# Fused attention and int8-style FFN on eight cores: staging of the transposed y, order of the raw weight loads, and a pause in GpSimd's first chain of weight sums

**Profiler page.** The page is one execution under the profiler, slowest core; times in us unless marked ns, Lnnn a source line. Parts: engine busy times, 40 slices in busy tenths (PEclk is TensorE's granted clock), DMA queues, the critical chain, the costliest instruction groups (busy, mean ns, idle before and its releaser), DMA issues.

```text
span 1400.5 us, 23209 instructions; the slowest of 8 cores (1378.5 to 1400.5 us)
## 1 busy us (share of the span) xinstructions
PE 1359.0 (97%) x7112; PEld 691.5 (49%) x7112; DVE 878.7 (63%) x1389; ACT 357.5 (26%) x643; POOL 596.0 (43%) x509
## 2 busy tenths in 40 slices
PE   6999999999999999899998999999999999999998
PEld 2476555554564444445554555444444444444443
DVE  0476655445665465656765676756767677777775
ACT  1133222212221111233332334134334112222221
POOL 5004522224321121987889689289999100000000
PEclk9999999999999999999999999999999999999999
DMA  9953954479988998799999978446763896666662
GB/s 138 163 107 73 173 130 112 104 140 195 215 173 186 188 246 133 137 162 170 164 176 149 170 187 178 95 102 177 192 140 106 247 281 187 204 205 199 202 205 79
DMA packets 229864, 230.63 MB, mean 165 GB/s; under 512 B 104432, under 2 KB 191984, under 8 KB 228720
## 3 DMA queue, kind: packets, MB, share of 16 engines
q1 hardware_dynamic: 208144, 158.37, 44.4%
q0 software_dynamic: 21600, 70.79, 30.9%
HBM read 178.52 MB, written 84.15 MB: 188 GB/s over the span
## 4 chain that ended last, share of the span: by engine, by line
PE 85%; DMA 10%; DVE 2%; SPq 1%; issue 1%; POOL 0%; ACT 0%; DVEq 0%; POOLq 0%; ACTq 0%
PE PS L570 31%; PE PS L711 18%; PE PS L522 8%; PE PS L546 7%; PE PS L443 6%; PE PS L435 6%; PE PS L589 4%; PE PS L426 4%; DMA hdram<-hsa 3%; DMA wrow<-wgu 1%; DMA hb<-hdram 1%; DMA wk<-wkt 1%; DMA ytd<-yz 1%; DMA xr<-x 1%; SPq L1547 1%
## 5 line engine op out<-in xcount | busy, mean ns | idle before, releaser
L570 PE MATMUL PS<-ys,w_x 128*128 128x428 bf16 (+1 forms) x1008 | 209.1, 356 | 0.0
L570 PE MATMUL PS<-yraw,wrow 128*128 128x428 bf16 (+1 forms) x672 | 141.3, 358 | 6.2 <-DVE yraw L948 6.2
L570 PEld LDWEIGHTS PS<-ys,w_x 128*128 128x128 bf16 x1008 | 98.2, 97 | 97.2 <-issue 1.1
L522 PE MATMUL PS<-xT,qT 128*128 128x512 bf16 (+3 forms) x640 | 126.1, 350 | 0.0
L808 ACT ACTIVATE sa<-PS 128x428 f32<-128x428 f32 x144 | 71.5, 530 | 201.5 <-PE PS L570 109.0
L546 PE MATMUL PS<-v,ET 128*128 128x512 bf16 x544 | 122.3, 379 | 0.1
L1105 DVE TENSOR_TENSOR hsa<-PS,sa 128x428 bf16<-128x428 f32 x144 | 82.5, 597 | 59.0 <-ACT sa L808 27.2
L570 PE MATMUL PS<-ys,w_r 128*128 128x428 bf16 (+1 forms) x504 | 111.8, 357 | 0.0
L570 PEld LDWEIGHTS PS<-yraw,wrow 128*128 128x128 bf16 x672 | 65.8, 98 | 71.6 <-issue 8.5
L1053 DVE TENSOR_REDUCE nmax<-PS 128x1 f32<-128x128 f32 (+15 forms) x32 | 41.3, 1291 | 90.8 <-PE PS L522 90.8
L589 PE MATMUL PS<-yraw,wrow 128*128 128x428 bf16 (+1 forms) x432 | 85.3, 360 | 3.1 <-DMA wrow<-wgu 3.1
(11 more groups left out here) (149 smaller groups left out, 2259.0 us busy)
## 6 DMA issues: line engine op xcount, KB each, us to landing
wrow<-wgu POOLq DMA_DIRECT2D x54, 512.0 KB, 10.0
hb<-hdram SPq DMA_DIRECT2D x16, 1536.0 KB, 9.7
xr<-x SPq DMA_DIRECT2D x32, 512.0 KB, 5.0
ydram<-xr SPq DMA_DIRECT2D x32, 512.0 KB, 6.1
xd<-ydram SPq DMA_DIRECT2D x32, 512.0 KB, 7.3
out<-xd SPq DMA_DIRECT2D x31, 512.0 KB, 3.0
hdram<-hsa SPq DMA_DIRECT2D x120, 107.0 KB, 7.4
wdx<-wst POOLq DMA_DIRECT2D x12, 896.0 KB, 7.1
```

What stands on the lines that cost most here:

```text
L522: mm = e.matmul(bank(c, w), q[:, dc, j * P:(j + 1) * P], xT[(4 * s + c) % NXT][:, dc, 0:w], start=dc == 0, stop=dc == ND - 1)
L570: mm = e.matmul(bank(k, t), wt[:, h, dc, :], y[:, dc, :], start=start and dc == 0, stop=dc == 3, skip_group_check=not start)
```

**Timings so far.**

| | us |
|---|---|
| time, median of 3 runs | 1415.9 |
| lowest and highest | 1393.68, 1417.42 |
| the profiled execution | 1402.06 |
| its span on the slowest core (core 2) | 1400.5 |
| spans of the eight cores | 1378.5 to 1400.5 |
| TensorE busy | 1359.0 (97%) |
| VectorE, GpSimd, ScalarE busy | 878.7, 596.0, 357.5 |

**Task.**

```python
def attn(x, Wq, Wk, Wv, Wo):                 # x: (16, 2048, 1024) float32
    q, k, v = x @ Wq, x @ Wk, x @ Wv         # all 1024 x 1024
    s = where(causal, q @ k.T, -inf) / 32
    return (softmax(s) @ v) @ Wo

def ffn(x, w_gate, w_up, w_down):            # int32 weights, hidden size 3072
    g = x @ (w_gate / 127).T
    u = x @ (w_up / 127).T
    return (silu(g) * u) @ (w_down / 127).T

x = layernorm(x + attn(x, ...))              # called y in the kernel
x = layernorm(x + ffn(x, ...))
```

**Modification.**

- The group-2 pieces of y go through two staging tiles in turn instead of one, and a piece is stored to DRAM one iteration after its transpose (`keep_piece(2, it - 2)`). The transpose is issued behind the first store of h of the iteration rather than ahead of it. Two slots of h move to other addresses, and one sum of group 2's y gets a wait for the store out of the slot that it now shares.
- The group-1 pieces are transposed in units 14 to 24 in a row (before: 13 to 17 and 20 to 25). In each unit the load of x is issued ahead of the transposes of y, and the store of the last staged piece at the head of the unit.
- GpSimd issues the raw weights of weight group 1 before the scale of the last two y tiles, not after it.
- Where the iteration before was plain (weight groups 2 and 11), GpSimd's chain stops after three sums until both in-place sums of y are done. Before, it went on, with waits that came at the fourth and the eighth sum. For weight group 2 the two loads of down weights (`load_wst`) go behind the loads of the next raw weights.
- The load of h for down block 1 is issued earlier in the last iteration.

```diff
-STAGE_UNITS = (13, 14, 15, 16, 17, 20, 21, 22, 23, 24, 25)
+STAGE_UNIT = 14
...
-    yz = [at(f"yz{i}", o * KB, [P, ND, P], BF16) for i, o in enumerate((204, 204, 116))]
+    yz = [at(f"yz{i}", o * KB, [P, ND, P], BF16) for i, o in enumerate((204, 116, 12))]
...
     HSA = [at(f"hsa{i}", o, [P, 428], BF16) for i, o in
-           enumerate((12 * KB, 13 * KB, 93 * KB, 148 * KB + 256, 148 * KB + 256 + 864, 182 * KB, 183 * KB, 206 * KB))]
+           enumerate((165 * KB, 206 * KB + 896, 93 * KB, 148 * KB + 256, 148 * KB + 256 + 864, 182 * KB, 183 * KB, 206 * KB))]
...
             elif op == 8:
                 e.wait_ge(dve_y, base + 8)
+                if g == 2:
+                    e.wait_ge(h_out[0], stored(G_OUT * N_A + 1, 0))
                 e.tensor_tensor(y31, p1, y13r, ALU.subtract).then_inc(dve_y, 1)
...
+        e.wait_ge(et_in[et_buf(NU - 1)], et_loads(NU - 1))
+        load_w(1)
+        load_w3(1)
         norm_scale(NU - 2)
         attended(NU - 2)
         norm_scale(NU - 1)
         attended(NU - 1)
-        e.wait_ge(et_in[et_buf(NU - 1)], et_loads(NU - 1))
-        load_w(1)
-        load_w3(1)
...
             for op in range(3):
                 w_sum(k, op)
-            if wst_too:
+            if plain(before):
+                e.wait_ge(dve_y, Y_DONE[2 * (k > 2)] - (k > 2))
+            elif wst_too:
                 load_wst(n)
             w_sum(k, 3)
-            if plain(before):
-                e.wait_ge(dve_y, Y_DONE[2 * (k > 2)] - 1)
-            for op in (4, 5):
-                w_sum(k, op)
+            w_sum(k, 4)
+            w_sum(k, 5)
             if k + 1 < KW and not plain(before):
                 e.wait_ge(pe_gu, pe_done(before, "d3a", 1))
                 load_w3(k + 1)
             w_sum(k, 6)
-            if wst_too:
-                load_wst(n + 1)
             if plain(before):
                 e.wait_ge(dve_y, Y_DONE[2 * (k > 2)])
+            elif wst_too:
+                load_wst(n + 1)
             w_sum(k, 7)
             w_sum(k, 8)
             if plain(before):
                 e.wait_ge(pe_gu, pe_done(before, "x31", 1))
                 load_w(k + 1)
                 load_w3(k + 1)
+                if wst_too:
+                    load_wst(n)
+                    load_wst(n + 1)
...
         def turn_piece(g, n):
-            r = PIECE[g] + n
+            r, m = PIECE[g] + n, staged(g, n)
             e.wait_ge(yb_out[x_slot(r)], x_uses(r))
-            if staged(g, n):
-                e.wait_ge(yz_out, staged(g, n))
-            e.dma_start_transpose(yz[g][:], ybf_dram.ap()[r * P:(r + 1) * P, :]).then_inc(yz_in, 16)
+            if g == 1 and n:
+                e.wait_ge(yz_out, 16 * m)
+            elif g == 2:
+                e.wait_ge(yz_out, 16 * (m - 1))
+            e.dma_start_transpose(yz[0 if g == 1 else 1 + n % 2][:], ybf_dram.ap()[r * P:(r + 1) * P, :]
+                                  ).then_inc(yz_in[m % 2], 16)
...
         for u in range(NU):
+            if 0 < u - STAGE_UNIT <= PIECES[1]:
+                keep_piece(1, u - STAGE_UNIT - 1)
             transpose(u)
...
             if u >= NXR:
                 store_y(u - NXR)
+            if NXR <= u < NU - 3:
+                load_x(u)
             if LEAD <= u < GSTEPS:
                 y_piece(u - LEAD)
             if u == GSTEPS - 2:
                 y_piece(PIECES[0] - 1)
-            if u - 1 in STAGE_UNITS:
-                keep_piece(1, STAGE_UNITS.index(u - 1))
-            if u in STAGE_UNITS:
-                turn_piece(1, STAGE_UNITS.index(u))
-            if NXR <= u < NU - 3:
-                load_x(u)
+            if 0 <= u - STAGE_UNIT < PIECES[1]:
+                turn_piece(1, u - STAGE_UNIT)
...
+            store_h(it, o[0])
             if 1 <= it <= PIECES[2]:
                 turn_piece(2, it - 1)
-            store_h(it, o[0])
...
             store_h(it, o[3])
-            if 1 <= it <= PIECES[2]:
-                keep_piece(2, it - 1)
+            if 1 < it <= PIECES[2]:
+                keep_piece(2, it - 2)
...
                 load_wd(18)
+                load_h(1)
...
             store_h(it, o[7])
+            if it == PIECES[2]:
+                keep_piece(2, it - 1)
         store_h(L, "c23")
         load_wd(19)
-        load_h(1)
```

More of the change, by code:

```diff
@@ L291, in build_program @@
     yt_in = [sem(f"yt_in{i}") for i in range(3)]
-    yz_in = sem("yz_in")
+    yz_in = [sem(f"yz_in{i}") for i in range(2)]
     yz_out = sem("yz_out")
@@ L1514, in staged @@
         def staged(g, n):
-            return 16 * (sum(PIECES[1:g]) + n)
+            return sum(PIECES[1:g]) + n
         def y_piece(n):
@@ L1522, in turn_piece @@
         def turn_piece(g, n):
-            r = PIECE[g] + n
+            r, m = PIECE[g] + n, staged(g, n)
             e.wait_ge(yb_out[x_slot(r)], x_uses(r))
-            if staged(g, n):
-                e.wait_ge(yz_out, staged(g, n))
-            e.dma_start_transpose(yz[g][:], ybf_dram.ap()[r * P:(r + 1) * P, :]).then_inc(yz_in, 16)
+            if g == 1 and n:
[4 more added lines that the diff above has]
+                                  ).then_inc(yz_in[m % 2], 16)
         def keep_piece(g, n):
-            e.wait_ge(yz_in, staged(g, n + 1))
-            e.dma_start(out=yt_dram.ap()[g, :, :, n * P:(n + 1) * P], in_=yz[g][:]).then_inc(yz_out, 16)
+            m = staged(g, n)
+            e.wait_ge(yz_in[m % 2], 16 * (m // 2 + 1))
+            e.dma_start(out=yt_dram.ap()[g, :, :, n * P:(n + 1) * P], in_=yz[0 if g == 1 else 1 + n % 2][:]
+                        ).then_inc(yz_out, 16)
         def reload(g, dc):
-            e.wait_ge(yz_out, staged(g, PIECES[g]))
+            e.wait_ge(yz_out, 16 * staged(g, PIECES[g]))
             e.dma_start(out=yraw[g][:, dc, :], in_=yt_dram.ap()[g, :, dc, 0:P * PIECES[g]]).then_inc(yt_in[g], 16)
```

**Predicted.** TensorE, busy 97% of the span, was the bound, so only its waits and lowered clock could be won back. Terms summed to about 16 us on the slowest core; 12 taken off 1402 gave 1390 us, range 1373 to 1410.

**Outcome.**

| | before | after |
|---|---|---|
| time, median | 1406.66 us (4 runs, 1393.68 to 1417.42) | 1428.36 us (4 runs: 1420.31, 1425.04, 1431.67, 1546.72) |
| profiled execution | 1402.06 us | 1431.67 us |
| spans of the eight cores | 1378.5 to 1400.5 | 1384.4 to 1429.4 |

The account below looks back on a forecast made before the run.

Parts of the forecast that it names:

- the load of x ahead of the transposes: Attention units: removes TensorE's 2.7 us wait behind line 958, though two transposes per unit in a row may delay others.
- The danger named: Units 14 to 24: packed transposes and store at unit head delay probability transposes, several 3 us waits or more, about 1412 us.
- The in-place sum: Line 948: with GpSimd standing still, about 1.04 us, 6.2 us gained; full clock behind it gives up to 2.4 us.
- The price of GpSimd's new order: Weight sums come later relative to TensorE, which may cost 0.5 to 1 us at the last two of them.
- The raw weights of group 1: Issued some 15 us earlier, remove the 3.1 us wait of the second plain iteration and perhaps 1 us of clock.
- The two staging tiles: Keep SyncE from standing in front of the stores of h; 1 of the 2.2 us there counted as gain.
- The earlier load of h: Down block 1: takes part of the 1.5 us wait at line 711 away; 1 us in the sum.
- 16 us of gains: Sum on the slowest core: 6.2 + 2 - 0.7 + 3.1 + 1 + 2.7 + 1 + 1.

Follow-up runs that it names:

- the GpSimd part alone: Kernel before plus earlier raw weights of group 1, pause of the first chain, down-weight loads behind raw weights: 1405.3 to 1407.72 us, ratio 0.9909.

**Why the prediction was wrong.**

**The main cause is the load of x ahead of the transposes.** The prediction counted this move as a gain: the wait behind line 958, 2.7 us in one piece on core 2, was to go. It grew to 11.3 us in eight waits there (lines 435 and 443 behind line 960), and attention ended 16 us later on the mean core and 32 us later on the slowest. With the load of x last and the rest of the new loop in place, these waits were at most 0.8 us on any core. SyncE issues in program order, and the load of x reuses the tile of a y whose store it has issued a moment before, so it must wait until that store has landed, 3 to 4 us. At the end of a unit that time was covered by the issue of two transposes; ahead of them it is added to every unit, and SyncE then waits again for the transpose or the store of the staged piece. SyncE's round per unit, 11.6 to 13.1 us in four staging units before, became 13.9 to 15.8, longer than TensorE's own rounds of 10.5 to 13.9 us at that place (355.72 to 416.68 us before the change), and each unit's transpose of the probabilities and each load of x came later. That this move is the cause was shown by runs. The kernel before with the new loop over the units alone started gate and up at 522.2 us on the mean of its cores instead of 506.1. With only the load of x put back behind the transposes it started at 502.9, 19 us sooner, and VectorE's waits for x fell from 27.7 to 2.2 us on one core. With only the store of the staged piece put back it stayed at 523.0. How much the move costs depends on the packing of the transposes: with the old pause of two units restored, all else of the change kept, the start was 514.6 instead of 521.9. The whole change with only the load of x put back was not run.

**On the slowest core a second wait came on top.** Of the 32 us by which core 2 was late, 17.4 were one wait of TensorE for a transpose of the probabilities. It was issued while three loads of raw weights were starting, and took 18.56 us to issue. The kernel before has a slow transpose at the same place (13.09 us to issue) without a wait of TensorE. That the late queue turned it into a wait is argued from the traces: waits of this kind of 10 us and more came in the kernels with the load of x ahead, on one to three of their eight cores, and never in the others.

**The danger named was a real place but the wrong move.** The prediction's strongest way to the other side was transposes packed into units 14 to 24 and the store at the head of each unit. With both of these in place and x last, attention ended 3 us sooner than before. The prediction said what would be late, the transposes of the probabilities, and even 1412 us for it, but gave it little weight, and saw the load of x as relief.

**The in-place sum: the step held.** It was to fall from 8.90 to about 1.04 us and to free 6.2 us of TensorE, and it did, also with the GpSimd part alone; the clock in a stretch of 30 us behind it rose from 0.92 to 1.00. The trace before shows a block by the other engine: the sum of two SBUF operands was stretched while GpSimd ran four sums on end, and ended only when that chain came to its wait. The Trainium skill's page "SBUF — State Buffer", section "Who interferes with whom", says that a VectorE instruction with two SBUF inputs contends with a GpSimd instruction that reads SBUF; by that rule the pause is the remedy, and the trace agrees, 8.90 against 1.04 us.

**The price of GpSimd's new order: a term at nothing that was not nothing.** The prediction asked 0.5 to 1 us for the pause. In iteration 2 that held: TensorE waited 0.5 us for a weight sum on core 2. But it waited another 5.3 us for weight sums in iteration 4, and for that the prediction had no term. The loads of the first down weights, moved behind those of the raw weights, made GpSimd wait 10.64 us, and the chain that iteration 4 needs began with the iteration instead of 15 us ahead of it. This is read from the rows; no run put these loads alone back. With the GpSimd part alone, gate and up behind the two plain iterations took 533.4 us against 528.8, though 6.2 us of waiting had gone from it, and all five kernels with that part took 531.6 to 534.8 there, the four without it 525.7 to 528.8. Some of that is longer waits for stores of h, with the GpSimd part alone on four cores instead of two; why GpSimd's later loads would bring these about is open.

**The raw weights of group 1: the step held.** The 3.1 us wait is gone, and the two plain iterations fell from 54.9 to 52.1 us on the mean core, also with the GpSimd part alone.

**The two staging tiles: a gain of 1 us expected, none found.** With the loop over the units put back, all else of the change kept, six of the eight cores still waited for stores of h, 1.8 to 14.8 us in all on each, and gate and up took 534.8 us behind the plain iterations. **The earlier load of h: none either.** TensorE's wait for h (1.5 us on core 2) gave way to a wait of 3.1 us for down weights, the last of whose loads now stand behind it; the down stage took 301.4 us against 301.6. Neither part was run alone.

**Summing gains of a core as if they were sure, and costs as if they were small**, is the step above these: 16 us of gains were taken from single waits, and no row was read for what SyncE's queue, which had no slack in units 20 to 24, would do with a wait moved forward in it.

**What to carry to other kernels.**

In a queue that issues in order, put what waits for a landing behind what is ready, above all when the wait is for a transfer issued a moment ago: measure the round of the queue, not the wait itself. A move that only shortens a wait of one consumer should be tried against the queue's round per unit; here a wait of 3 to 4 us moved forward by two instructions made attention 19 us longer on the mean core. Whoever reorders the loads of one engine should look where the work behind them is needed next: here the pause itself cost TensorE 0.5 us, and the loads moved behind others 5.3 us two iterations on.

**What the runs showed of the hardware.**

Pairs of cores ran at 0.81 of the clock for some 160 us. The kernel before with its group-1 transposes in units 14 to 24, the staged piece's store at the head of the unit and the load of x last, core 4 (busy of each engine, PEclk, DMA share, GB/s), with the waiting for the in-place sum in the first stretch:

```profile
560.00:580.00 20.00, 16.64 (x75) 8.22 (x76) 12.81 (x18) 5.83 (x12) 18.87 (x16) 0.76 0.78 137
580.00:700.00 120.00, 120.00 (x548) 59.50 (x547) 67.56 (x121) 37.12 (x78) 82.41 (x63) 0.81 0.67 150
...
740.00:760.00 20.00, 20.00 (x112) 10.70 (x111) 13.28 (x24) 8.04 (x17) 11.57 (x10) 1.00 0.79 167
```

Core 6 of the same execution:

```profile
580.00:700.00 120.00, 120.00 (x663) 64.13 (x661) 81.64 (x148) 43.97 (x93) 102.54 (x77) 1.00 0.95 178
```

TensorE is busy all the time in both and gets through 548 matmuls in one and 663 in the other. 0.81 lies between the two levels of 1.2 and 2.4 GHz, and it is steady. In this execution cores 4 and 5 had it, and the six others were at 1.00 from 580 to 700 us. The two had spans of 1413 and 1415 us, the others 1381.7 to 1389.2. Such a core has a mean clock of about 0.97, and in the lists of clocks these always came as 0 and 1, 2 and 3, 4 and 5 or 6 and 7. Among cores with a mean clock above 0.96 they were 40 of 108 of the kernel before, 18 of 32 of the one with the new loop and x last, 2 of 44 and 0 of 28 of the two with the new loop and x ahead, and 0 of 148 of the five kernels with the GpSimd part of the change. So the GpSimd part, whose direct gain was lost again within the stage (1391.7 us on the mean undisturbed core against 1388.3), went with a time 0.9% shorter than that of the kernel before in the session in which every execution of the latter had such cores. What triggers the episodes is open: in the traced case it began behind the 6.2 us stall, but all eight cores had that stall and two had the episode, and two kernels with that stall and a late, scattered start of gate and up hardly had it.

The Trainium skill's page "TensorE: Matmul & The Clock Gate", section "Seeing it yourself", tells of a peak-current limiter at 13/16 of the clock (81.2%) that takes a whole die once three of its cores run dense matmuls. The level agrees with the 0.81 here, and 0.81 is also the lowest mean clock of the executions left out. The extent in the traced execution does not agree: cores 6 and 7 stayed at 1.00 beside cores 4 and 5, and six of eight cores kept full clock through 120 us of dense matmuls.
